# Scaling the edge features of a graph network's third layer on VectorE instead of GpSimd

## The chip, the cores and the metric

One core of one Trainium2 chip runs the whole kernel, four graph layers one after another. The metric is the device time of one execution in microseconds. Before the change the median of three runs is 5574.59 us (5573.2 to 5577.44).

## The reference

Four layers work on 6250 nodes with 64 features and 206,250 edges; after each comes a residual and a layer normalisation. The change touches the third:

```python
def _mlp(h, W, b, gamma, beta):
    h = h @ W + b
    mu = jnp.mean(h, axis=0)
    var = jnp.var(h, axis=0)
    h = (h - mu) * jax.lax.rsqrt(var + EPS) * gamma + beta
    return h * jax.nn.sigmoid(h)
...
msg = _mlp(jnp.concatenate([x[row], edge_attr], axis=1), W1, b1, g1, be1)
sums = jax.ops.segment_sum(msg, col, num_segments=N)
cnt = jax.ops.segment_sum(jnp.ones((msg.shape[0],), msg.dtype), col, num_segments=N)
agg = sums / jnp.maximum(cnt, 1.0)[:, None]
return _mlp(jnp.concatenate([x, agg], axis=1), W2, b2, g2, be2)
```

The mean and the variance run over all edges, so the messages need two passes over the edges: one for `h` and its moments, one for the normalisation, the Silu (`h * sigmoid(h)`) and the sum by destination node.

## The kernel before, in words

Edges are sorted by destination and cut into 403 groups of 512, each as four sub-blocks (`SUB`) of 128. The first pass of the third layer (semaphores `e1_`) computes `h` for each group and writes it to `h_edges` in DRAM, together with a 0/1 matrix (`W` = 24 columns for each sub-block) that says to which node of a window of 24 each edge belongs. At its end VectorE works out one scale and one shift per feature (`bn_scale`, `bn_shift`).

The second pass (`e2_`, from L1623) is the stage of the change. It works on pairs of groups, 202 in all, the last with one group alone. For a pair p:

- SyncE loads both groups, 352 KB, into one of eight slots of `h` (L1657); it waits until the pair eight back is summed.
- GpSimd multiplies by the scale, one instruction for each group, `h` into one of four slots of `hs` (L1676). It waits for the landing and for the Silu of the pair four back, which frees the slot.
- VectorE adds the shift in place, one instruction for the pair (L1701).
- ScalarE takes the Silu, `hs` into one of two slots of `msg` (L1745). It waits until the pair two back is summed.
- TensorE multiplies the messages with the 0/1 matrices into one of two PSUM banks `e_s` (L1767).
- VectorE adds each group's 24 columns into `acc` at a place that it reads from a table into registers (L1709, L1715).

VectorE's order is written out by hand: in its step for pair p it waits for the sums of p, adds the first group, shifts pair p + 2, adds the second group. Each engine has a loop of its own with its turns unrolled over `TURN` = 8 pairs; `rounds` and `peeled` are the helpers that lay the turns out (L40, L47), `done(n)` is the count to wait for once pair n is through. Tables of ScalarE's functions are loaded by an instruction that the compiler puts ahead of the Silu in a loop body. The `general` branches run only for inputs that don't fit the windows, and these do; both branches are in the program.

Of the kernel before, what the change touches and what calls it, by code (L numbers as in the profile page):

```python
def build(nc, P, out, E):
# [5 lines left out]
    ALU, ACT, AX = mybir.AluOpType, mybir.ActivationFunctionType, mybir.AxisListType  # L7

    N, D = out.shape
# [4 lines left out]
    SUB, LANES = 4, 128  # L14
    GE = SUB * LANES
    NG = -(-E // GE)
# [4 lines left out]
    W = 24  # L21
# [10 lines left out]
    CR = 4  # L32
# [3 lines left out]
    def done(n):  # L36

        return n + (1 + CR)

    def rounds(eng, step, total, unroll):  # L40
        with eng.Fori(0, total // unroll) as i:
            for k in range(unroll):
                step(i, k)
        for k in range(total % unroll):
            step(total // unroll, k)
# [15 lines left out]
    h_edges = dram("h_edges", (NG, LANES, SUB * REC))  # L61
# [17 lines left out]
    with whole:  # L79
# [76 lines left out]
        def by_flag(eng, general, dense):  # L156
            outside_some = eng.value_load(flag[0:1, 0:1], min_val=0, max_val=1)
            with eng.If(outside_some):
                general()
            with eng.Else():  # L160
                dense()
# [22 lines left out]
        with ExitStack() as c:  # L184
# [19 lines left out]
            block = c.enter_context(stage_block(own))  # L204
# [21 lines left out]
            @block.sync  # L226
            def _(sp):
                sp.dma_start(dst_i[:, :], P["dst_l"]).then_inc(s_dst, 16)
                sp.dma_start(idx0[:, :], group_cols(P["src_l"], 0, RING)).then_inc(s_pre, 16)
                sp.dma_start(src_i[:, :], P["src_l"]).then_inc(s_src, 16)  # L230
                sp.wait_ge(cleared, 4)
                for to, of in loads:
                    sp.dma_start(to, of).then_inc(s_load, 16)
                past = NP + W - N - 1
                sp.dma_start(counts[:, N + 1:NP + W, :].rearrange("p d h -> p (d h)"), czero[:, 0:past * HI]).then_inc(s_zero, 16)
                sp.wait_ge(s_zero, 16)
                sp.wait_ge(s_load, len(loads) * 16)
# [182 lines left out]
        with ExitStack() as c:  # L420
# [16 lines left out]
            msg = sb("l0_msg", [128, 2, SUB, 1 + D], ctx=c)  # L437
# [3 lines left out]
            ps_s = c.enter_context(nc.psum_tensor("l0_ps_s", [128, 512], fp32))  # L441
# [1179 lines left out]
                nc.vector.tensor_tensor(bn_shift[:, :], mean[:, :], row_be1[:, :], ALU.add)  # L1621

        with ExitStack() as c:  # L1623
            PAIRS, TURN, SLOTS_H = (NG + 1) // 2, 8, 8
            sem, own = stage_semaphores(c, "e2_")
            s_h = [sem(f"h{k}") for k in range(SLOTS_H)]
            scaled, shifted, message, summed, added, pe_turn = (sem(n) for n in ("scaled", "shifted", "message", "summed", "added", "pe_turn"))
# [11 lines left out]
            def groups_of(p):  # L1639
                return 1 if isinstance(p, int) and 2 * p + 1 == NG else 2  # L1640

            def values(k, q):
                return h[:, k, q, 0:SUB * D].rearrange("p (s f) -> p s f", f=D)

            @block.sync
            def _(sp):
                def general():
                    gen.sync(sp, lambda g: sp.dma_start(h[:, 0, 0, :], h_edges[bass.ds(g, 1)].rearrange("a p r -> (a p) r")).then_inc(gen_h, 16))

                def windows():  # L1650
                    def step(i, k):
                        p = i * TURN + k
                        if not isinstance(p, int) or p >= SLOTS_H:
                            sp.wait_ge(summed, done(p - SLOTS_H))
                        p = sp.snap(p) if not isinstance(p, int) else p
                        n = groups_of(p)
                        sp.dma_start(h[:, k, 0:n, :], h_edges[bass.ds(p * 2, n)].rearrange("q p r -> p q r")).then_inc(s_h[k], 16)  # L1657
                    peeled(sp, step, PAIRS, TURN)

                by_flag(sp, general, windows)  # L1660

            @block.gpsimd
            def _(pool):
                def general():
                    pool.sem_inc(scaled, 1)

                def windows():
                    pool.sem_inc(scaled, CR)

                    def step(i, k):  # L1670
                        p = i * TURN + k
                        n = groups_of(p)
                        pool.wait_ge(s_h[k], (i + 1) * 16)
                        pool.wait_ge(message, done(p - 4))
                        for q in range(n):
                            last = nc.gpsimd.tensor_tensor(hs[:, k % 4, q * SUB:(q + 1) * SUB], values(k, q), scale_bc, ALU.mult)  # L1676
                        last.then_inc(scaled, 1)
                    rounds(pool, step, PAIRS, TURN)

                by_flag(pool, general, windows)  # L1680

            @block.vector
            def _(dve):
                def general():
                    def make(g):
                        dve.wait_ge(gen_h, (g + 1) * 16)
                        nc.vector.tensor_tensor(hs[:, 0, 0:SUB], values(0, 0), scale_bc, ALU.mult).then_inc(gen_scaled, 1)
                        dve.wait_ge(gen_scaled, g + 1)
                        nc.vector.tensor_tensor(hs[:, 0, 0:SUB], hs[:, 0, 0:SUB], shift_bc[:, 0:SUB], ALU.add).then_inc(gen_shifted, 1)
                    gen.vector(dve, make)  # L1690

                def windows():
                    dve.sem_inc(shifted, CR)
                    dve.sem_inc(added, 1)

                    def shift(i, k):
                        i, k = i + k // TURN, k % TURN
                        p = i * TURN + k
                        n = groups_of(p)
                        dve.wait_ge(scaled, done(p))  # L1700
                        nc.vector.tensor_tensor(hs[:, k % 4, 0:n * SUB], hs[:, k % 4, 0:n * SUB], shift_bc[:, 0:n * SUB], ALU.add).then_inc(shifted, 1)  # L1701
                    for k in range(2):
                        shift(0, k)

                    def step(i, k):
                        p = i * TURN + k
                        n = groups_of(p)
                        ahead = not isinstance(i, int) or p + 2 < PAIRS
                        _, starts = nc.values_load_multi_w_load_instructions(  # L1709
                            base[0:1, bass.ds(p * 2, n)], engines=[mybir.EngineType.DVE], min_val=0, max_val=N,  # L1710
                            skip_runtime_bounds_check_because=SAFE)
                        dve.wait_ge(summed, done(p))
                        for q in range(n):
                            dve.wait_ge(added, p * 2 + q + 1)
                            nc.vector.tensor_tensor(acc[0:D, bass.ds(starts[q], W)], acc[0:D, bass.ds(starts[q], W)],  # L1715
                                                    ps_s[k % 2][0:D, q * W:(q + 1) * W], ALU.add).then_inc(added, 1)
                            if q == 0 and ahead:
                                shift(i, k + 2)

                    turns = (PAIRS - 3) // TURN  # L1720
                    with dve.Fori(0, turns) as i:
                        for k in range(TURN):
                            step(i, k)
                    for k in range(PAIRS - turns * TURN):
                        step(turns + k // TURN, k % TURN)

                by_flag(dve, general, windows)

            @block.scalar
# [20 lines left out]
            @block.tensor  # L1750
            def _(pe):
                def general():
                    gen.tensor(pe)

                def windows():
                    pe.sem_inc(summed, CR)

                    def step(i, k):
                        p = i * TURN + k
                        if not isinstance(p, int) or p >= 2:  # L1760
                            pe.wait_ge(added, 2 * (p - 1) + 1)
                        pe.wait_ge(message, done(p))
                        pe.sem_inc(pe_turn, 1)
                        for q in range(groups_of(p)):
                            for s in range(SUB):
                                at = SUB * D + s * W
                                last = nc.tensor.matmul(ps_s[k % 2][0:D, q * W:(q + 1) * W], msg[:, k % 2, q * SUB + s, :], h[:, k, q, at:at + W],  # L1767
                                                        start=s == 0, stop=s == SUB - 1)
                        last.then_inc(summed, 1)
                    peeled(pe, step, PAIRS, TURN)  # L1770

                by_flag(pe, general, windows)
# [300 lines left out]
```

## Time and profile before

| | before |
|---|---|
| median of three runs | 5574.59 us |
| the profiled execution | 5587.96 us |
| its span | 5586.1 us |
| mean granted TensorE clock | 0.738 |
| TensorE busy in the span | 3938.7 us (71%) |
| VectorE | 2704.2 us (48%) |
| ScalarE | 2030.7 us (36%) |
| GpSimd | 3482.5 us (62%) |
| DMA traffic | 863.01 MB, mean 154 GB/s |

All rows come from the one profiled execution; its time stands beside its span because the difference lies around the span. Busy shares are averages over stages that differ: the stage of the change is a stretch of less than a tenth of the span near its end. Times in rows count from the span's start. PE is TensorE, PEld its weight loads, DVE is VectorE, ACT ScalarE, POOL GpSimd, SP SyncE. A q behind an engine's name is its sequencer.

### The profile page before, as it was taken

What the parts mean: (1) busy time and instruction counts of PE and PEld (TensorE: products, weight loads), DVE (VectorE), ACT (ScalarE), POOL (GpSimd) and SP (SyncE); (2) the same over time, 40 slices, a digit from 0 to 9 for tenths busy, and PEclk for the clock granted to TensorE, in tenths of its full rate; (3) what the DMA queues carried; (4) which work ended last, traced back from release to release, by engine and by line L of the source; (5) the groups of instructions that cost most, each with busy time, mean ns of one, the idle gap of its engine ahead of it and who ended that gap; (6) DMA issues with size and microseconds to landing.
All of it is one profiled execution on the core that took longest, in us unless ns stands there. A gap on an engine that the chain in (4) does not pass through costs nothing. (4 is left out here: it accounts for less than half of the span.)

```text
span 5586.1 us, 114369 instructions
## 1 busy us (share of the span) xinstructions
PE 3938.7 (71%) x27939; PEld 3125.8 (56%) x28140; DVE 2704.2 (48%) x10121; ACT 2030.7 (36%) x4324; POOL 3482.5 (62%) x3638
## 2 busy tenths in 40 slices
PE   5887888888887887989755555555555555488778
PEld 3555555555555553988644444444444444488678
DVE  6666766676666664333333333333333333355543
ACT  4666666666666663112111111111111111133421
POOL 6777777777777770000277777777777777688500
PEclk9999999999999995999855555555555555555589
DMA  3333333333333331878656565656566565455377
GB/s 90 99 102 99 102 99 100 101 100 101 99 101 100 99 97 56 335 282 321 219 168 168 168 168 159 176 158 175 161 170 166 167 170 157 129 167 166 103 289 287
DMA packets 744101, 863.01 MB, mean 154 GB/s; under 512 B 470730, under 2 KB 575643, under 8 KB 718651
## 3 DMA queue, kind: packets, MB, share of 16 engines
q1 hardware_dynamic: 626558, 751.31, 41.9%
q0 software_dynamic: 103168, 105.85, 9.5%
q10 hardware_dynamic: 14078, 3.21, 0.3%
q14 instruction: 272, 2.23, 0.1%
q8 instruction: 25, 0.41, 0.0%
HBM read 583.56 MB, written 276.43 MB: 154 GB/s over the span
## 5 line engine op out<-in xcount | busy, mean ns | idle before, releaser
L180 POOL DMA_INDIRECT e_rows<-tab_t,e_idx x1612 | 1551.4, 962 | 1093.4 <-DMA e_idx<-in_src_l 610.4
L180 POOL DMA_INDIRECT l_comb<-in_x_rows,l_idx x1612 | 1578.8, 979 | 518.6 <-issue 486.4
L1521 PE MATMUL e_p<-w_e1e,e_att 64*128 64x64 f32 x3224 | 785.2, 422 | 657.4 <-DVE e_h L1580 552.2
L1521 PEld LDWEIGHTS e_p<-w_e1e,e_att 64*128 64x128 f32 x3224 | 716.6, 325 | 726.5 <-issue 726.5
L1580 DVE TENSOR_TENSOR e_h<-e_p,e_rows 128x256 f32<-128x256 f32 x403 | 170.6, 423 | 1402.3 <-DMA e_rows<-tab_t,e_idx 1398.5
L1550 ACT ACTIVATE e_sq<-e_h 128x256 f32<-128x256 f32 x403 | 168.0, 417 | 1735.8 <-DVE e_h L1580 1735.8
L581 DVE TENSOR_SCALAR l_hot_key<-l_iota_k,keys 128x392 bf16<-128x392 f16 x1612 | 543.3, 337 | 0.0
L1529 PE MATMUL e_b<-ident_b,e_blk 128*128 128x128 bf16 x2401 | 294.9, 312 | 327.7 <-ACT e_turned_b L1539 327.7
L696 PE MATMUL l_ps_c<-l_hot_key,l_hot_lane 128*128 128x512 bf16 x1411 | 454.1, 393 | 79.2 <-DVE l_hot_key L581 64.5
L727 PEld LDWEIGHTS l_ps_m<-w_m,l_hid 81*128 81x128 f32 x3224 | 445.2, 203 | 77.4 <-ACT l_hid L814 28.9
L711 PE MATMUL l_ps_t<-ident,l_comb 128*88 128x128 f32 x1612 | 262.7, 287 | 286.5 <-DMA l_comb<-in_x_rows,l_idx 284.3
L727 PE MATMUL l_ps_m<-w_m,l_hid 81*128 81x128 f32 x3224 | 462.3, 290 | 0.0
L798 ACT CAST l_chunk_counts<-l_ps_c 128x784 bf16<-128x784 f32 x403 | 327.3, 812 | 370.9 <-PE l_ps_c L696 363.9
L1529 PEld LDWEIGHTS e_b<-ident_b,e_blk 128*128 128x128 bf16 x2401 | 249.6, 161 | 356.7 <-issue 350.9
L1092 PE MATMUL gs_ps<-y,gs_blocks 128*128 128x192 bf16 x4802 | 419.9, 248 | 41.6 <-DMA gs_blocks<-counts 41.3
L720 PE MATMUL l_ps_h<-l_comb_t,l_w_all 128*80 128x512 f32 x806 | 448.2, 639 | 0.0
L580 DVE TENSOR_SCALAR l_hot_lane<-l_iota_k,keys 128x128 bf16<-128x128 f16 x1612 | 432.8, 269 | 17.9 <-issue 12.8
L1092 PEld LDWEIGHTS gs_ps<-y,gs_blocks 128*128 128x128 bf16 x4802 | 407.7, 142 | 45.1 <-issue 42.0
L1767 PE MATMUL e_s<-e_h,e_msg 128*64 128x24 f32 x3224 | 368.6, 281 | 90.6 <-ACT e_msg L1745 69.6
L609 DVE TENSOR_TENSOR l_win_counts<-l_win_counts,l_chunk_counts 128x392 bf16 x1209 | 430.3, 356 | 1.7 <-DVE l_win_counts L598 0.2
L1676 POOL TENSOR_TENSOR e_hs<-e_h,bn_scale 128x256 f32<-128x256 f32 x403 | 349.9, 894 | 108.4 <-ACT e_msg L1745 81.1
L1767 PEld LDWEIGHTS e_s<-e_h,e_msg 128*64 128x64 f32 x3224 | 355.1, 225 | 104.7 <-issue 104.5
(252 smaller groups left out, 5271.8 us busy)
## 6 DMA issues: line engine op xcount, KB each, us to landing
gs_blocks<-counts SPq DMA_DIRECT2D x98, 1568.0 KB, 8.3
counts<-l_win_counts SPq DMA_DIRECT2D x403, 294.0 KB
e_blk<-counts SPq DMA_DIRECT2D x49, 1568.0 KB
turned_counts<-e_turned_b SPq DMA_DIRECT2D x49, 1568.0 KB
r_blocks<-turned_counts SPq DMA_DIRECT2D x49, 1568.0 KB, 8.4
h_edges<-e_h SPq DMA_DIRECT2D x403, 176.0 KB
e_h<-h_edges SPq DMA_DIRECT2D x201, 352.0 KB
e_att<-in_att_t SPq DMA_DIRECT2D x403, 128.0 KB, 2.7
```

Source lines behind the costliest of these rows:

```text
L180: nc.gpsimd.indirect_dma_start(out=to[:, k, s, 0:D], out_offset=None, in_=tab, in_offset=bass.IndirectOffsetOnAxis(ap=idx[:, at:at + 1], a ...
L580: nc.vector.tensor_scalar(hot_lane[:, k % 2, s, :], iota_k[:, 0:LANES], lane, None, ALU.is_equal)
L581: last = nc.vector.tensor_scalar(hot_key[:, k % 2, s, 0:KEYS], iota_k[:, :], key, None, ALU.is_equal)
L609: nc.vector.tensor_tensor(to, to, chunk_counts[:, m, s - 1, :], ALU.add).then_inc(piled, 1)
L696: last = nc.tensor.matmul(ps_c[:, s, :], hot_lane[:, k % 2, half * 2 + s, :], hot_key[:, k % 2, half * 2 + s, :], start=True, stop=True)
L720: nc.tensor.matmul(ps_h[k % 2][0:H, :], w_all[:, k, :], comb_t[:, k, :], start=True, stop=True).then_inc(hidden, 1)
L727: last = nc.tensor.matmul(ps_m[:, s * 2 * D:(s + 1) * 2 * D], hid[0:H + 1, k % 2, s * 128:(s + 1) * 128], w_m2[:, :], start=True, stop=True)
L1092: last = nc.tensor.matmul(run.ps[k % 2][:, 0:parts], run.stationary(k, h), run.y3[:, h, 0:parts], start=h == 0, stop=not itself and h == H ...
L1521: last = nc.tensor.matmul(ps_p[k % 2][:, s * D:(s + 1) * D], att[:, k, s * LANES:(s + 1) * LANES], w_e1e[:, :], start=True, stop=True)
L1529: last = nc.tensor.transpose(ps_b[j % 2][:, n * LANES:(n + 1) * LANES], blk[:, :, j * BATCH + n], ident_b[:, :])
L1676: last = nc.gpsimd.tensor_tensor(hs[:, k % 4, q * SUB:(q + 1) * SUB], values(k, q), scale_bc, ALU.mult)
L1767: last = nc.tensor.matmul(ps_s[k % 2][0:D, q * W:(q + 1) * W], msg[:, k % 2, q * SUB + s, :], h[:, k, q, at:at + W], start=s == 0, stop=s ...
```

## The change

The scaling goes from GpSimd to VectorE, still one instruction for each group, and GpSimd has no work left in this stage. VectorE's step for pair p is now: add the first group of p, scale both groups of p + 2, add the second group of p, shift p + 2. The wait for the landing of `h` moves with the scaling. `TURN` is 16 instead of 8, so that each loop turn is unrolled over 16 pairs; the slots of `h` stay eight, so their index becomes `k % SLOTS_H`, and `landed` gives the count of landings to wait for.

```diff
-            PAIRS, TURN, SLOTS_H = (NG + 1) // 2, 8, 8
+            PAIRS, TURN, SLOTS_H = (NG + 1) // 2, 16, 8
...
+            def landed(i, k):
+
+                return (i * (TURN // SLOTS_H) + k // SLOTS_H + 1) * 16
...
-                        sp.dma_start(h[:, k, 0:n, :], h_edges[bass.ds(p * 2, n)].rearrange("q p r -> p q r")).then_inc(s_h[k], 16)
+                        sp.dma_start(h[:, k % SLOTS_H, 0:n, :], h_edges[bass.ds(p * 2, n)].rearrange("q p r -> p q r")).then_inc(s_h[k % SLOTS_H], 16)
...
-            @block.gpsimd
-            def _(pool):
...
-                    def step(i, k):
-                        p = i * TURN + k
-                        n = groups_of(p)
-                        pool.wait_ge(s_h[k], (i + 1) * 16)
-                        pool.wait_ge(message, done(p - 4))
-                        for q in range(n):
-                            last = nc.gpsimd.tensor_tensor(hs[:, k % 4, q * SUB:(q + 1) * SUB], values(k, q), scale_bc, ALU.mult)
-                        last.then_inc(scaled, 1)
-                    rounds(pool, step, PAIRS, TURN)
...
+                    def scale(i, k):
+                        i, k = i + k // TURN, k % TURN
+                        n = groups_of(i * TURN + k)
+                        dve.wait_ge(s_h[k % SLOTS_H], landed(i, k))
+                        for q in range(n):
+                            last = nc.vector.tensor_tensor(hs[:, k % 4, q * SUB:(q + 1) * SUB], values(k % SLOTS_H, q), scale_bc, ALU.mult)
+                        last.then_inc(scaled, 1)
...
                     for k in range(2):
+                        scale(0, k)
                         shift(0, k)
...
                             if q == 0 and ahead:
-                                shift(i, k + 2)
+                                scale(i, k + 2)
+                        if ahead:
+                            shift(i, k + 2)
```

On VectorE, one step of the loop before (the add of the first group of a pair, the shift of the pair two on, the add of the second group, the register load for the next step):

```order
L1715 TENSOR_TENSOR acc<-acc,e_s 64x24
L1700 REGISTER_ALU
L1701 TENSOR_TENSOR e_hs<-e_hs,bn_shift 128x512
L1714 REGISTER_ALU
L1715 ISA
L1715 TENSOR_TENSOR acc<-acc,e_s 64x24
L1709 ISA
L1709 TENSOR_LOAD base
```

The same step with the change:

```order
L1709 TENSOR_TENSOR acc<-acc,e_s 64x24
L1686 TENSOR_TENSOR e_hs<-e_h,bn_scale 128x256 x2
L1708 REGISTER_ALU
L1709 ISA
L1709 TENSOR_TENSOR acc<-acc,e_s 64x24
L1693 REGISTER_ALU
L1694 TENSOR_TENSOR e_hs<-e_hs,bn_shift 128x512
L1703 ISA
L1703 TENSOR_LOAD base
```

The two scalings stand between the adds, and the shift has moved behind the second add, ahead of the register load.

On GpSimd, the beginning and the end of its loop body in this stage, as the difference between the two programs:

```order
-L41 ISA
-L1674 ISA
-L1676 ISA
-L1676 TENSOR_TENSOR e_hs<-e_h,bn_scale 128x256 x2
...
-L41 REGISTER_ALU
-L41 COMPARE_AND_BRANCH
-L1676 TENSOR_TENSOR e_hs<-e_h,bn_scale 128x256 x3
```

The whole loop is gone from GpSimd. Counted in the built programs, VectorE's loop body of this stage goes from 84 instructions to 199.

## Rows read from the trace of the kernel before

**Rows 1.** Timeline, start and end: start us, duration us, engine, line, operation, [idle before, releaser].

```profile
4829.38 1.20 DVE L1701 TENSOR_TENSOR e_hs<-e_hs,bn_shift 128x512 f32<-128x512 f32 x1 [18.52 <-POOL e_hs L1676]
4832.72 1.46 PEld L1767 LDWEIGHTS e_s<-e_h,e_msg 128*64 128x64 f32 x13 [26.66 <-issue]
...
5266.15 0.17 DVE L1715 TENSOR_TENSOR acc<-acc,e_s 64x24 f32 x1 [0.38 <-PE e_s L1767]
```

**Rows 2.** Busy time in a stretch: PE, PEld, DVE, ACT, POOL, clock, DMA share, GB/s.

```profile
4835.00:5264.00 429.00, 364.34 (x3188) 350.95 (x3188) 223.09 (x599) 153.58 (x223) 342.85 (x395) 0.50 0.57 163
```

**Rows 3.** Timeline of the steady part, some 20 us around one turn of the loop.

```profile
4950.06 1.87 PE L1767 MATMUL e_s<-e_h,e_msg 128*64 128x24 f32 x16
...
4951.36 1.28 ACT L1745 ACT_TABLE_LOAD   x1 [1.45 <-DVE e_hs L1701]
...
4953.40 3.49 PEld L1767 LDWEIGHTS e_s<-e_h,e_msg 128*64 128x64 f32 x32 [1.59 <-issue]
...
4963.29 1.86 POOL L1676 TENSOR_TENSOR e_hs<-e_h,bn_scale 128x256 f32<-128x256 f32 x2 [0.15 <-ACT e_msg L1745]
4963.33 1.78 PEld L1767 LDWEIGHTS e_s<-e_h,e_msg 128*64 128x64 f32 x16 [0.23 <-issue]
...
4965.45 0.17 DVE L1715 TENSOR_TENSOR acc<-acc,e_s 64x24 f32 x1 [0.80 <-PE e_s L1767]
4965.56 1.02 DVE L1701 TENSOR_TENSOR e_hs<-e_hs,bn_shift 128x512 f32<-128x512 f32 x1
...
4966.62 0.63 ACT L1745 ACTIVATE e_msg<-e_hs 128x512 f32<-128x512 f32 x1 [1.39 <-DVE e_hs L1701]
...
4967.36 1.78 PEld L1767 LDWEIGHTS e_s<-e_h,e_msg 128*64 128x64 f32 x16 [0.23 <-issue]
...
4968.69 1.28 ACT L1745 ACT_TABLE_LOAD   x1 [1.45 <-DVE e_hs L1701]
4969.59 0.17 DVE L1715 TENSOR_TENSOR acc<-acc,e_s 64x24 f32 x1 [0.91 <-PE e_s L1767]
4969.70 0.69 DVE L1701 TENSOR_TENSOR e_hs<-e_hs,bn_shift 128x512 f32<-128x512 f32 x1
```

**Rows 4.** Lines L1745, L1676, L1709, L1721: durations in ns (min/median/max), idle by releaser.

```profile
L1745 ACT ACT_TABLE_LOAD  x25: 1283/1283/1283, 4830.7 to 5246.0; - x25
...
  issue: 27.3, 2
...
L1709 DVEq TENSOR_LOAD <-base x202: 315/528/543, 4831.4 to 5265.6; - x101
...
L1721 DVEq FUSED_REGOPS  x24: 85/85/92, 4831.3 to 5230.3; - x24
```

**Rows 5.** Timeline of VectorE at the end of the third layer's first loop.

```profile
4803.51 0.42 DVE L1584 TENSOR_TENSOR e_sum_q<-e_sum_q,e_sq 128x256 f32<-128x256 f32 x1
4803.84 0.42 DVE L1587 TENSOR_TENSOR e_sum_h<-e_sum_h,e_h 128x256 f32<-128x256 f32 x1
```

**Rows 6.** Timeline of VectorE in the first layer's loop, and line L598's idle time.

```profile
226.13 0.18 DVE L613 TENSOR_TENSOR l_win_counts<-l_win_counts 128x49 bf16<-128x49 bf16 x1
230.09 0.39 DVE L598 MEMSET l_win_counts<- 128x392 uint32 x1 [3.78 <-issue]
...
  issue: 164.2, 48
```

**Rows 7.** DMA queues (packets, MB, share): 266.5 to 306.9; 4900 to 5240; whole span.

```profile
q14 instruction: 5, 0.04, 0.3%
...
q1 hardware_dynamic: 42611, 56.47, 58.0%
...
q14 instruction: 272, 2.23, 0.1%
```

**Rows 8.** VectorE between the jump, the fourth and the fifth of such transfers: busy, clock, DMA.

```profile
307.60:318.35 10.75, 5.49 (x24) 0.91 0.33 90
318.35:333.10 14.75, 11.70 (x51) 0.95 0.41 108
```

More of the change, by code:

```diff
@@ L1656, in step @@
                         n = groups_of(p)
-                        sp.dma_start(h[:, k, 0:n, :], h_edges[bass.ds(p * 2, n)].rearrange("q p r -> p q r")).then_inc(s_h[k], 16)
+                        sp.dma_start(h[:, k % SLOTS_H, 0:n, :], h_edges[bass.ds(p * 2, n)].rearrange("q p r -> p q r")).then_inc(s_h[k % SLOTS_H], 16)
                     peeled(sp, step, PAIRS, TURN)
                 by_flag(sp, general, windows)
-            @block.gpsimd
-            def _(pool):
[L1664 to L1668, printed above, removed]
-                    def step(i, k):
-                        p = i * TURN + k
-                        n = groups_of(p)
-                        pool.wait_ge(s_h[k], (i + 1) * 16)
-                        pool.wait_ge(message, done(p - 4))
-                        for q in range(n):
-                            last = nc.gpsimd.tensor_tensor(hs[:, k % 4, q * SUB:(q + 1) * SUB], values(k, q), scale_bc, ALU.mult)
-                        last.then_inc(scaled, 1)
-                    rounds(pool, step, PAIRS, TURN)
-                by_flag(pool, general, windows)
             @block.vector
@@ L1692, in windows @@
                 def windows():
-                    dve.sem_inc(shifted, CR)
+                    for s_ in (scaled, shifted):
+                        dve.sem_inc(s_, CR)
                     dve.sem_inc(added, 1)
+                    def scale(i, k):
[5 more added lines that the diff above has]
+                        last.then_inc(scaled, 1)
                     def shift(i, k):
@@ L1766, in step @@
                                 at = SUB * D + s * W
-                                last = nc.tensor.matmul(ps_s[k % 2][0:D, q * W:(q + 1) * W], msg[:, k % 2, q * SUB + s, :], h[:, k, q, at:at + W],
+                                last = nc.tensor.matmul(ps_s[k % 2][0:D, q * W:(q + 1) * W], msg[:, k % 2, q * SUB + s, :], h[:, k % SLOTS_H, q, at:at + W],
                                                         start=s == 0, stop=s == SUB - 1)
```

## The prediction

> **What bounds the kernel now.** I read the page's slices first and then only the stretch that the change touches. The third layer's second loop runs from the first matmul on `e_s` at 4832.72 us to the last add into `acc` at 5266.15 us [rows 1], 433 us of the 5586 us span; nothing outside it is edited. In the stage's steady part no engine is full: of 429 us TensorE is busy 364, GpSimd 343, VectorE 223, ScalarE 154, the granted clock is 0.50 all through (the 1.2 GHz level), and the DMA engines are at 0.57 [rows 2]. So a chain of waits, not an engine, must set the pace, and the timeline shows which.
>
> Follow one pair of groups in the steady rhythm [rows 3]. Weight loads start at 4963.33; the add of that pair starts at 4965.45, 2.12 us later; 0.11 us on VectorE starts the shift of the pair two further on (4965.56, 1.02 us); ScalarE starts its Silu at 4966.62 (0.63 us); TensorE starts that pair at 4967.36. The ring is TensorE(p), add(p), shift(p+2), Silu(p+2), TensorE(p+2): 2.12 + 0.11 + 1.02 + 0.04 + 0.63 + 0.11 = 4.03 us for two pairs, and 4967.36 - 4963.33 = 4.03. Two such rings, of even and of odd pairs, are interleaved. VectorE idles 0.80 us ahead of each add because the matmuls have to end first; TensorE alone needs 1.74 us a pair when it runs without gaps (3.49 us for 32 weight loads, [rows 3]). GpSimd (4963.29, 1.86 us for two scalings) waits 0.15 us each time, but for the Silu of the pair four back, whose slot it overwrites; its result is read several us later. GpSimd is busy, yet off the ring.
>
> Once in eight pairs ScalarE loads its table again: 1.28 us, standing in the ring at 4951.36 and 4968.69 [rows 3]. From load to load is 17.33 us, against 4 x 4.03 = 16.12 without it. There are 25 such loads [rows 4], one per turn of ScalarE's loop.
>
> **What the change does to the ring.** Removed: 403 scalings on GpSimd, nothing of them on the ring. With them goes their overlap with the shift: 1.02 us where GpSimd's scaling ran beside it, 0.69 us where GpSimd stood idle (4969.70, [rows 3]). Gain 0.33 us per ring turn.
>
> Added: two scalings of 128x256 on VectorE, between the first add and the second, and the second add now ahead of the shift. Both are on the ring. Operations of that shape on VectorE with two SBUF inputs take 0.42 us and start 0.33 to 0.34 us after each other [rows 5]; I take 0.34. From first add to shift is then 0.11 + 0.34 + 0.34 + 0.11 (the second add, as short as the first; the wait for the scalings ends beneath it) = 0.90 instead of 0.11. Ring: 2.12 + 0.90 + 0.69 + 0.04 + 0.63 + 0.11 = 4.49 us.
>
> The new wait for the landing of `h` stands ahead of the scaling, and the add and shift queue behind it; the loads are issued eight pairs early as before, and GpSimd waited for them only at the start (27.3 us, two times, [rows 4]), so I cost it at nothing. If that cover went, each late load would stop both rings. The register load ahead of each add (0.53 us, [rows 4]) fits into VectorE's idle 0.80 us now. Step length on VectorE is 0.90 + 0.69 = 1.6 us, under the 2.25 us per pair, so it still fits; bounds are nothing and the full reading, in the rivals below.
>
> Twice the turn: ScalarE loads its table once in 16 pairs. A turn of 16 pairs is 8 x 4.49 + 1.28 = 37.2 us against 2 x 17.33 = 34.67 us: +2.5 us, times 202/16 = 12.6, is +32 us. At the start scale and shift end sooner (the first shift took 1.20 us beside GpSimd, [rows 1]): -1 us. Sum without anything else: **+31 us**.
>
> **The longer loop body on VectorE.** Body lengths come from counting the built program: VectorE's body in this loop has 84 instructions before and 199 after. In the first layer VectorE's body has 309, and each time it jumps back the engine stands still: the last operation starts at 226.13, the next one at 230.09 with 3.78 us idle and no releaser but "issue" [rows 6]; in all 164.2 us at 48 places, 3.4 us each. In one such turn five transfers run on the instruction queue; in 340 us of the loop in question only the data queue is listed, and no instruction queue [rows 7]. Here VectorE jumps back without a gap: 0.91 us idle before the add at 4969.59, as elsewhere [rows 3]. The bodies of 90 and 94 instructions elsewhere show no such stall. So somewhere between 94 and 309 a body stops being kept, and 199 is between.
>
> Where it flips: 272 of these transfers carry 2.23 MB, 8 KB each [rows 7]. Of the five, two fall in mid-turn, 14.75 us and 51 VectorE operations apart [rows 8], which in the built program is 128 instructions. I read that as blocks of 128 and a crossing of a block's edge at each. The soonest of these packets starts 0.3 us after the body's 54th instruction has run; allowing for the delay the edge is at the 53rd to 55th. The body of 309 lies in three blocks, those of 90 and 94 in one or two. Counted forward from there (branches to the next instruction left out, as no row shows them), the edges in the new body of 199 are 16 later: at the 69th to 71st and the 197th to 199th. The closing branch is the 199th. The body most likely reaches into a third block by a hair, and then is fetched anew in each of the 11 jumps (12 turns, the last falls through).
>
> Price of one: after the odd pair's add VectorE needs 1.1 us to the jump (0.90 to the shift, then register steps of under 0.1 us each), 3.4 us for the fetch, and 0.95 us to its next add (the register load's 0.53 and some more such steps, [rows 4]; an estimate). The odd pair's add is itself 1.87 us, one pair's matmuls [rows 3], after the even pair's. Together 7.3 us. In the turn's first pair the add is anyway late by the table load: 0.90 + 0.69 + 0.04 + 1.28 + 0.63 + 0.11 + 2.12 = 5.8 us. So 1.5 us is left over, 1.9 if the rings stand evenly apart. DMA is busier here (0.57 against 0.33 to 0.41, [rows 2, 8]), so a fetch may take longer; I take 2.0 us, bounds 1.4 and 3. Times 11: **+22 us**, from 15 to 33.
>
> By a rule of the Trainium skill, page Runtime: NRT & Kernel Launch, section Instruction fetch mechanics, an engine other than TensorE keeps 512 instructions, fetched in blocks of 256, and a taken jump stalls only when its target is outside the two blocks held. A body of 199 then never stalls, and the sum stays at +31 us; that is the first rival. The rows differ from it on the size of a transfer, 8 KB and 128 instructions apart.
>
> Sum: +31 + 22 = +53 us. Against the profiled execution's 5588 us that is 5641 us; it lay 13.4 us over the median of the timed runs, 5574.6, so I forecast 5627 us.
>
> **Rivals.**
> - *No refetch.* The edge falls one or two instructions behind the closing branch. For it: the margin is three instructions, and blocks not run between the two loops could shift it. Against it: the count above. Time 5574.6 + 31 = 5606 us.
> - *Not slower: the scalings cost half.* At the ring's multiply, if VectorE took a 128x256 scaling in 0.17 us instead of 0.34, the ring is 4.15 us, a turn 34.5 us against 34.67, and with the start the time is 5571 us. It decides from 0.18 us a scaling down. For it: the multiply with a broadcast scale is not among VectorE's operations of this stage, so no row shows it. Against it: two-input operations of this shape take 0.42 us [rows 5]. Refetches would bring it back to about 5593.
> - *The register load comes out from under the shift.* If it starts only when the shift ends, VectorE's step is 1.6 + 0.10 + 0.53 + 0.25 = 2.5 us a pair, more than 2.33, and the stage is VectorE-bound: 202 x 2.47 = 499 us against 470: 5635 us, with refetches 5657. For it: the load stands behind the shift in the order now, where it stood behind the last add. Against it: the next add came 0.80 us after the last one in the rows of before, and a load of 0.53 us plus its register steps would not have left it there had it not started before that add ended.
>
> **Chances.** Forecast with refetch 0.50 (its own range 5616 to 5640), no refetch 0.32, register load exposed 0.08, half-price scalings 0.06, anything else 0.04. A measurement of this kernel tells about 0.2%, 11 us, from no change. Faster needs the third rival and more: 0.04. Same 0.05, slower 0.91. The range runs from below the no-refetch case to near the register-load one: 5596 to 5650.
>
> **What would show it.** In the new profile the shift should take 0.69 us everywhere, a scaling 0.42, two pairs on TensorE 4.5 us; 12 table loads; the stage about 485 us long. With refetch, VectorE shows 11 idle times put down to "issue" of over 3 us and the instruction queue about 55 more transfers. A ring near 4.0 us, or scalings under 0.3 us, would make the whole sum wrong; gaps of TensorE waiting for DMA would mean that a load is late.

## The result and the profile after

The changed kernel takes 5600.16 us (median; 5590.51 to 5606.81) against 5574.59 us. The recorded ratio is 1.0048, 95% interval 1.0037 to 1.0059 (the two medians alone give 1.0046). It is slower, inside the range, but by 26 us where 53 were forecast. Of the cases that the prediction named, "no refetch" (5606 us) is the one that happened.

The busy times over the span, first line of the page's first part and two lines of its second:

```profile
PE 3925.9 (70%) x27939; PEld 3120.3 (56%) x28140; DVE 2797.6 (50%) x10524; ACT 2015.9 (36%) x4311; POOL 3115.6 (56%) x3235
...
DVE  6676766667666664333333333333333333566743
...
POOL 5777777777777770000277777777777777100000
```

GpSimd lost 367 us of work (3482.5 before) and VectorE gained only 93 (2704.2 before): 403 scalings keep VectorE busy for 150 us, and its 202 shifts went from 186 to 140 us without GpSimd beside them. A sum of busy time would have called this a gain.

The same stretch of the second loop as in [rows 2], columns as there:

```profile
4835.00:5264.00 429.00, 339.22 (x2960) 328.24 (x2959) 291.61 (x925) 128.70 (x195) 0.00 (x0) 0.50 0.54 154
```

TensorE ran 2960 matmuls in it instead of 3188, at the same granted clock of 0.50, and no engine is full here either. The timeline at the loop's start and in its steady part (start us, duration us, engine, line, operation, idle before and releaser):

```profile
4799.01 0.22 DVE L1621 TENSOR_TENSOR bn_shift<-e_mean,row_be 128x64 f32<-128x64 f32 x1
4802.92 5.52 SPq L1661 DMA_DIRECT2D e_h<-h_edges  x8
4807.10 0.76 DVE L1686 TENSOR_TENSOR e_hs<-e_h,bn_scale 128x256 f32<-128x256 f32 x2 [7.87 <-DMA e_h<-h_edges]
4807.89 0.69 DVE L1694 TENSOR_TENSOR e_hs<-e_hs,bn_shift 128x512 f32<-128x512 f32 x1
...
4810.73 1.46 PEld L1763 LDWEIGHTS e_s<-e_h,e_msg 128*64 128x64 f32 x13 [16.28 <-issue]
...
4828.51 3.59 PEld L1763 LDWEIGHTS e_s<-e_h,e_msg 128*64 128x64 f32 x32 [0.83 <-issue]
...
4830.64 0.17 DVE L1709 TENSOR_TENSOR acc<-acc,e_s 64x24 f32 x1 [1.05 <-PE e_s L1763]
4830.74 0.74 DVE L1686 TENSOR_TENSOR e_hs<-e_h,bn_scale 128x256 f32<-128x256 f32 x2
4831.41 0.17 DVE L1709 TENSOR_TENSOR acc<-acc,e_s 64x24 f32 x1
4831.52 0.69 DVE L1694 TENSOR_TENSOR e_hs<-e_hs,bn_shift 128x512 f32<-128x512 f32 x1
4832.24 0.63 ACT L1741 ACTIVATE e_msg<-e_hs 128x512 f32<-128x512 f32 x1 [1.99 <-PE e_s L1763]
...
4832.94 3.59 PEld L1763 LDWEIGHTS e_s<-e_h,e_msg 128*64 128x64 f32 x32 [0.84 <-issue]
```

Follow one ring: weight loads start at 4828.51 and 4832.94, two pairs and 4.43 us apart. Between the adds of 4830.64 and 4831.41 stand the two scalings; the shift starts 0.88 us after the first add (0.11 before the change, [rows 3]) and takes 0.69 us instead of 1.02. The row of the Silu (4832.24) names TensorE as its releaser, but the shift whose result it reads ended at 4832.21, 0.03 us ahead of it, and the pair whose slot it overwrites was summed before 4830.64. VectorE's lines in this loop:

```profile
L1686 DVE TENSOR_TENSOR e_hs<-e_h,bn_scale x403: 407/408/426, 4807.1 to 5273.1; 128x256 f32<-128x256 f32 x135
...
L1694 DVE TENSOR_TENSOR e_hs<-e_hs,bn_shift x202: 426/692/694, 4807.9 to 5273.6; 128x512 f32<-128x512 f32 x101
...
L1741 ACT ACT_TABLE_LOAD  x12: 1283/1283/1283, 4808.7 to 5218.3; - x12
```

Twelve table loads, (5218.3 - 4808.7) / 11 = 37.24 us apart. And what VectorE waits for in the loop, with the instruction queues' share of the DMA traffic of that stretch, 4815 to 5256 us:

```profile
DVE acc L1709 <- PE e_s L1763: 138.1, 178, 2.5
DVE acc L1709 <- issue: 3.2, 12, 0.3
...
q14 instruction: 2, 0.02, 0.0%
```

None of the "issue" waits is over 0.3 us, and q14, the instruction queue of [rows 7], moved two packets. There is no refetch.

Set side by side in the profiled executions (5587.96 us before, 5600.16 after), the difference of 12.2 us splits so:

| stretch | before, us | after, us | difference |
|---|---|---|---|
| up to the end of `bn_shift` | 4810.9 | 4799.2 | -11.6 |
| from there to the first matmul on `e_s` | 21.9 | 11.5 | -10.4 |
| first matmul to last add into `acc` | 433.4 | 465.7 | +32.3 |
| from there to the end | 319.9 | 321.9 | +1.9 |

Nothing in front of the first line's end is edited, and in nine of the eleven kernels that follow this point lies at 4795 to 4805 us; the profiled execution of before was a long one, so the first line's gain is not the change's. (The change does reach the front of the execution, with a loss; that comes with GpSimd's experiment below.) The other lines make +23.8 us, or 1.0043, inside the interval of the timed runs.

### The profile page after: what moved, and what is told of

Its sections match the earlier page's. It is cut to its first block and busy times, and to the rows that moved or that the text cites. A ratio compares the mean times of both kernels' runs of the same rounds, so it can differ in the third digit from the quotient of the medians.

```text
span 5598.4 us, 113823 instructions
## 1 busy us (share of the span) xinstructions
PE 3925.9 (70%) x27939; PEld 3120.3 (56%) x28140; DVE 2797.6 (50%) x10524; ACT 2015.9 (36%) x4311; POOL 3115.6 (56%) x3235
## 5 line engine op out<-in xcount | busy, mean ns | idle before, releaser
L580 DVE TENSOR_SCALAR l_hot_lane<-l_iota_k,keys 128x128 bf16<-128x128 f16 x1612 | 433.5, 269 | 18.0 <-issue 13.5
L711 PEld LDWEIGHTS l_ps_t<-ident,l_comb 128*88 128x88 f32 x1612 | 157.4, 125 | 370.9 <-DMA l_comb<-in_x_rows,l_idx 355.0
```

The lines of the kernel that those rows point to most:

```text
L580: nc.vector.tensor_scalar(hot_lane[:, k % 2, s, :], iota_k[:, 0:LANES], lane, None, ALU.is_equal)
L711: last = nc.tensor.transpose(ps_t[k % 2][0:COMB, s * 128:(s + 1) * 128], comb[:, k, s, :], ident[:, :])
```

## The experiments

Two readings had to be told apart for each of three things: what slows the loop (the ring), why nothing was fetched anew, and where the 10 us at the start come from. All ratios are against the kernel before on the same chip. "Loop" is first matmul on `e_s` to last add into `acc`, "start" is end of `bn_shift` to first matmul, and "turn" is the mean distance of two table loads of ScalarE. "Primed" is one small GpSimd multiply put behind its last gather; "increments" are instructions on VectorE that raise a semaphore nothing waits for, put ahead of its loop to move the loop's place in the program.

| kernel | ratio, 95% interval | loop, us | start, us | turn, us |
|---|---|---|---|---|
| before | 1 | 433.4 | 21.9 | 17.31 (8 pairs) |
| changed | 1.0048 (1.0037 to 1.0059) | 465.7 | 11.5 | 37.24 (16) |
| changed, 8 pairs a turn | 1.0072 (1.0055 to 1.0089) | 483.5 | 11.8 | 19.30 (8) |
| GpSimd scales, 16 a turn | 0.9972 (0.9961 to 0.9983) | 418.3 | 23.0 | 33.42 (16) |
| before, GpSimd primed | 0.9985 (0.9975 to 0.9995) | 433.4 | 12.8 | 17.31 (8) |
| the two above together | 0.9956 (0.9944 to 0.9969) | 417.9 | 12.3 | 33.38 (16) |
| changed, 12 increments | 1.0048 (1.0031 to 1.0065) | 466.0 | 11.8 | 37.26 (16) |
| scalings off the ring | 0.9916 (0.9892 to 0.9941) | 387.7 | 11.2 | 31.00 (16) |
| off the ring, 24 a turn | 0.9900 (0.9884 to 0.9917) | 383.3 | 11.3 | 45.97 (24) |
| changed, 24 a turn | 1.0042 (1.0026 to 1.0059) | 460.4 | 11.8 | 55.19 (24) |
| same, 50 increments | 1.0066 (1.0049 to 1.0083) | 472.4 | 12.4 | 56.63 (24) |
| same, 178 increments | 1.0091 (1.0075 to 1.0108) | 472.1 | 24.6 | 56.66 (24) |
| before, first layer shifted | 1.0022 (1.0013 to 1.0032) | 433.5 | 22.4 | 17.30 (8) |

**Each half of the change alone: scalings on VectorE with 8 pairs a turn, and 16 pairs a turn with the scalings on GpSimd.**

```diff
-            PAIRS, TURN, SLOTS_H = (NG + 1) // 2, 16, 8
+            PAIRS, TURN, SLOTS_H = (NG + 1) // 2, 8, 8
```

> Scaling on VectorE as in the changed kernel, but eight pairs in a turn. Theory (the ring on VectorE is 4.43 to 4.47 us for two pairs, a table load adds its 1.28 us once a turn, and no refetch is in play): a turn of 8 pairs is 4 x 4.45 + 1.28 = 19.1 us, first matmul to last add about 480 us against 466 of the changed kernel; 13 more table loads at 1.2 us, so about 15 us slower than the changed kernel, near 1.0075 of before. Rival (the table load hides in the longer ring's slack): same 466 us and no more than 3 us from the changed kernel.

For the other half the kernel before gets `TURN` 16 and the slot index `k % SLOTS_H`.

> Scaling stays on GpSimd, the turn is 16 pairs on all engines. Theory (ring 4.03 us, table load once in 16 pairs): 8 x 4.03 + 1.28 = 33.5 us a turn against 34.67, 433 - 15 = 418 us from first matmul to last add, time 0.9973 of before. Rival (the doubled turn itself costs, by fetches of the longer code): 433 us or more, ratio 1.000 or above.

Measured: 1.0072 and a loop of 483.5 us for the first, 0.9972 and 418.3 us for the second. The scalings cost 50 us of loop (47 with 16 pairs a turn), the longer turn gives 15 (GpSimd) or 18 (VectorE) back. The change is two edits of opposite sign.

**The scalings off the ring.** The same instructions on the same engine in another order: VectorE scales pair p + 3 behind the second add.

```diff
                             if q == 0 and ahead:
-                                scale(i, k + 2)
-                        if ahead:
-                            shift(i, k + 2)
+                                shift(i, k + 2)
+                        if not isinstance(i, int) or p + 3 < PAIRS:
+                            scale(i, k + 3)
```

> The changed kernel with VectorE's step in another order: add first group of p, shift p + 2, add second group of p, scale both groups of p + 3 (one pair further ahead, with scale(0, 2) ahead of the loop). The scalings are still VectorE's, but stand behind the second add, off the ring TensorE(p), add(p), shift(p + 2), Silu(p + 2), TensorE(p + 2). Theory (the +32 us are the two scalings and the second add standing on the ring): ring 2.12 + 0.11 + 0.69 + 0.04 + 0.63 + 0.11 = 3.70 us per two pairs against 4.45, close to what TensorE needs for two pairs without gaps (3.49 to 3.74), turn of 16 pairs 8 x 3.7 + 1.3 = 31 us against 37.2, first matmul to last add 380 to 395 us against 466, start 11 to 12 us as in the changed kernel; time over before 0.985 to 0.989. Rival (VectorE's own step sets the pace: waits, register steps and the register load of 0.53 us come out from under its work): period stays at 2.2 us or more a pair, loop 445 to 470 us, ratio 1.001 to 1.005.

Timeline of this kernel (columns as above):

```profile
4939.76 20.29 PE L1764 MATMUL e_s<-e_h,e_msg 128*64 128x24 f32 x174
...
4943.64 0.17 DVE L1710 TENSOR_TENSOR acc<-acc,e_s 64x24 f32 x1 [0.34 <-PE e_s L1764]
4943.75 0.69 DVE L1694 TENSOR_TENSOR e_hs<-e_hs,bn_shift 128x512 f32<-128x512 f32 x1
4944.36 0.17 DVE L1710 TENSOR_TENSOR acc<-acc,e_s 64x24 f32 x1
4944.45 0.74 DVE L1686 TENSOR_TENSOR e_hs<-e_h,bn_scale 128x256 f32<-128x256 f32 x2
4944.47 0.63 ACT L1742 ACTIVATE e_msg<-e_hs 128x512 f32<-128x512 f32 x1 [1.26 <-DVE e_hs L1694]
4945.44 0.17 DVE L1710 TENSOR_TENSOR acc<-acc,e_s 64x24 f32 x1 [0.25 <-PE e_s L1764]
...
4947.34 0.17 DVE L1710 TENSOR_TENSOR acc<-acc,e_s 64x24 f32 x1 [0.34 <-PE e_s L1764]
...
4835.00:5200.00 365.00, 341.12 (x2982) 329.78 (x2982) 289.81 (x934) 130.16 (x198) 0.00 (x0) 0.50 0.64 178
```

The first adds of 4943.64 and 4947.34 are two pairs apart: 3.70 us, the sum to the hundredth. But the first line shows TensorE in an unbroken run of 174 matmuls, and the last line, the busy time of a stretch, has it at 341 of 365 us (VectorE 290). So here TensorE's own pace and the ring come out alike, the 3.70 us don't tell them apart, and this way there is little left to gain. VectorE does exactly the work of the changed kernel, in 78 us less. So VectorE's load never was the price; the place of the scalings was. The rival, that the steps of VectorE's sequencer set the pace, falls. At 0.9916 this kernel beats both.

**Does GpSimd's first operation explain the start?** In the kernel before, with one GpSimd multiply of 128x64 into scratch added after its last gather of the third layer's first loop:

```diff
                 for k in range(NG % RING):
                     step(NG // RING, k)
+                nc.gpsimd.tensor_tensor(primed[:, :], row_g1[:, :], row_g1[:, :], ALU.mult)
```

> The kernel before with one small multiply on GpSimd (128x64, result unused) behind the last gather of the loop ahead. Theory (GpSimd needs some 8 us to begin its first arithmetic after a long run of gathers: its first scaling starts at 4827.94 although the first load had landed when its sequencer passed the wait at 4819.38): the 8 us move under the loop ahead and its closing arithmetic; from the end of bn_shift to the first matmul 13 to 14 us instead of 21.9, ratio 0.9985. Rival (the 8 us are loads that land late, all eight at once): 21 to 22 us, ratio 1.000.

The first scaling of the kernel before, its first load, and the first of GpSimd's sequencer steps of L1674, which waits for that load:

```profile
4814.32 5.40 SPq L1657 DMA_DIRECT2D e_h<-h_edges  x8
...
L1674 POOLq FUSED_REGOPS  x25: 43/43/53, 4819.4 to 5236.5; - x25
...
4827.94 6.40 POOL L1676 TENSOR_TENSOR e_hs<-e_h,bn_scale 128x256 f32<-128x256 f32 x8 [26.97 <-issue]
```

and the same of the primed one:

```profile
4792.52 0.28 POOL L1510 TENSOR_TENSOR e_primed<-row_g 128x64 f32<-128x64 f32 x1 [7.22 <-issue]
...
4798.77 30.14 SPq L1659 DMA_DIRECT2D e_h<-h_edges  x18
...
4803.28 8.90 POOL L1678 TENSOR_TENSOR e_hs<-e_h,bn_scale 128x256 f32<-128x256 f32 x11 [10.47 <-DMA e_h<-h_edges]
```

From first load to first scaling it is 13.6 us before and 4.5 us primed; in the changed kernel, where VectorE scales, 4.2. The releaser says it too: before it was "issue", not the DMA, and the sequencer had passed the wait for the first load at 4819.4, 8.5 us ahead of the scaling. GpSimd's first arithmetic after a stretch of gathers alone started some 9 us late. In the primed kernel the multiply itself stands idle for 7.22 us, where the end of the first loop hides it. The loop itself stayed at 433.4 us. Why GpSimd needs this time no run shows.

The changed kernel has no GpSimd arithmetic behind these gathers, and it doesn't get rid of the time: it turns up at the front of the execution. The instruction of L244 there, which prepares a constant, in the kernel before and in the changed one:

```profile
1.30 0.29 POOL L244 TENSOR_SCALAR_AFFINE_SELECT ident<-ident 128x128 f32<-128x128 f32 x1 [0.24 <-POOL ident L242]
...
11.35 2.64 POOL L244 TENSOR_SCALAR_AFFINE_SELECT ident<-ident 128x128 f32<-128x128 f32 x1 [10.29 <-issue]
```

It waits 9.9 to 10.9 us in all eight kernels whose last work on GpSimd is a gather, and 0.2 to 0.5 us in all five whose last work there is a scaling. That the state of GpSimd is carried from one execution to the next is the plain reading; no run tested it by itself. VectorE's first clearing of `l_win_counts` in the first layer starts at 71.14 us instead of 67.22, so 3.9 us of it reach other engines; how much of that is left at the end the spread of single profiles hides.

Then both gains of the GpSimd version together:

> Two edits that each paid alone, together: scale on GpSimd as before, 16 pairs to a turn, and one 128x64 multiply of GpSimd after its last gather of the third layer's first loop, into scratch that nothing reads. If the two gains are independent: loop 418 us (as with 16 pairs a turn alone), start 13 us (as with the multiply alone, against 22 to 23), ratio 0.9972 - 0.0015 = 0.9957 or a little under, since 9 to 10 us of start is 0.17%. Rival (the priming gain was not the start but chance): 0.997.

0.9956, loop 417.9, start 12.3: they add up, as expected.

**Why was nothing fetched anew?** First, 12 increments of a semaphore that nothing waits for were put ahead of VectorE's loop in the changed kernel, so that the body of 199 could not miss its third block "by a hair".

```diff
                     dve.sem_inc(added, 1)
+                    for _ in range(12):
+                        dve.sem_inc(padding, 1)
```

> The changed kernel with 12 increments of an unused semaphore on VectorE ahead of its loop, so that the same body of 199 instructions begins 12 instructions later in the code. Theory (the body now ends just short of a block's edge, and a body in three blocks is fetched anew at each jump): the body reaches some ten instructions into a third block, VectorE stands 3.2 to 3.6 us at each of 11 jumps, some 55 more transfers on the instruction queue, and the stage is 15 to 33 us longer than 466 us; ratio about 1.009. Rival (a body of 199 is kept wherever it lies): 466 us, no extra transfers, ratio 1.0048.

Nothing moved: 1.0048, every jump 0.31 to 0.34 us from the branch to the sequencer's next instruction. My theory fell. A body in three blocks of 128 is kept. Next, the changed kernel with 24 pairs a turn, whose body has 296 instructions:

> The changed kernel with 24 pairs to a turn of the loop; VectorE's body has 296 instructions instead of 199. Without refetch: two pairs in 4.45 us as in the changed kernel, a turn of 24 pairs 12 x 4.45 + 1.5 = 55 us, 9 table loads instead of 12, first matmul to last add 462 us (466 in the changed kernel), ratio 1.004. Theory A (a body is fetched anew when it is longer than what is kept, and the limit lies between 199 and 296): a gap of 3.3 us or so between VectorE's jump and its next instruction at each of 7 jumps, five transfers on the instruction queue per turn as in the first layer, and 1.5 to 2 us of it left over at each jump behind the table load: loop 473 to 478 us, ratio 1.006 to 1.007. Theory B (the limit lies above 296, near the first layer's 309, or depends on something else there): jumps of 0.3 us, no more than a few such packets in the loop, 462 us.

Again jumps of 0.31 to 0.35 us, 1.0042, and a loop 5 us shorter by four table loads fewer. The body of 309 in the first layer is only 13 instructions longer. Its edges, by the prediction's count, are at the 54th, 182nd and 309th or 310th, so it reaches, or just fails to reach, a fourth block; the body of 296 has its edges at the 70th and 198th. So either length or place decides, and that can be tried in both directions: push the 296 into a fourth block, and pull the 309 out of it.

> The changed kernel with 24 pairs to a turn (VectorE's body of 296 instructions, which showed no refetch) and 50 increments of a semaphore that nothing waits for on VectorE ahead of its loop, so that the body starts 50 instructions later in the program. By the count of the prediction the edges of the transferred blocks of 128 then lie at the body's 20th, 148th and 276th instruction, and the body of 296 lies in four blocks instead of three (edges at 70 and 198). Theory A (position decides: the first layer's body of 309 is refetched because it reaches into one block more than is kept): now the gap of 3.3 us between jump and next instruction appears at each of 7 jumps, with five transfers on the instruction queue per turn, loop 473 to 478 us instead of 460, ratio 1.0065 to 1.007. Theory B (length decides, with the limit between 296 and 309, or something else of the first layer's loop): jumps of 0.3 us, loop 462 us, ratio 1.0042 to 1.0045.

> The kernel before with 108 increments of a semaphore that nothing waits for on VectorE ahead of its loop in the first layer, whose body of 309 instructions is fetched anew at every jump. The body starts 108 instructions later, so that the edges of the blocks of 128 move from its 54th, 182nd and 309th or 310th instruction to its 74th and 202nd: three blocks for certain. Theory A (position decides): the gaps of 3.2 to 3.6 us at 47 jumps shrink to 0.3 us, the instruction queue carries some 230 packets less over the whole execution, and the first layer's loop, where TensorE is busy for 1517 of 1850 us, gets shorter by anything between nothing and 47 x 3.1 = 146 us; ratio 0.975 to 1.000. Theory B (length decides, 309 is too long wherever it lies): gaps and packets stay, ratio 1.000 to 1.001 (the increments themselves take some 3 us once).

The kernel with 50 increments, VectorE's waits and the queues over 4815 to 5256 us, and three rows of its timeline:

```profile
q14 instruction: 37, 0.30, 0.2%
...
DVE acc L1711 <- issue: 5.9, 11, 3.3
...
4986.18 0.69 DVE L1696 TENSOR_TENSOR e_hs<-e_hs,bn_shift 128x512 f32<-128x512 f32 x1
4986.80 3.49 PEld L1765 LDWEIGHTS e_s<-e_h,e_msg 128*64 128x64 f32 x32 [1.84 <-issue]
...
4990.48 0.17 DVE L1711 TENSOR_TENSOR acc<-acc,e_s 64x24 f32 x1 [3.61 <-PE e_s L1765]
```

and the same place in the kernel with 24 pairs and no increments:

```profile
q14 instruction: 2, 0.02, 0.0%
...
4972.49 0.69 DVE L1694 TENSOR_TENSOR e_hs<-e_hs,bn_shift 128x512 f32<-128x512 f32 x1
...
4973.55 3.49 PEld L1763 LDWEIGHTS e_s<-e_h,e_msg 128*64 128x64 f32 x32 [2.35 <-issue]
...
4975.67 0.17 DVE L1709 TENSOR_TENSOR acc<-acc,e_s 64x24 f32 x1 [2.50 <-PE e_s L1763]
```

Thirty-five packets more, five for each of seven jumps, and 3.0 to 3.9 us from the branch to the next instruction. The releaser of the add is still given as TensorE, but the add starts 3.68 us after the weight loads where 2.12 would do (4975.67 - 4973.55): VectorE came 1.56 us late to sums that were ready, and the shift and the matmuls behind it are late by as much. In the profile only the longer wait (3.61 against 2.50 us) and the queue betray it. Instructions and waits are otherwise the same; place alone turned the refetch on.

In the first layer, place alone turned it off. VectorE in the kernel before with 108 increments ahead of that loop, at the jump (compare [rows 6]), its issue waits there, and the instruction queue over the whole execution (compare [rows 7]):

```profile
233.03 0.18 DVE L616 TENSOR_TENSOR l_win_counts<-l_win_counts 128x49 bf16<-128x49 bf16 x1
233.48 0.39 DVE L601 MEMSET l_win_counts<- 128x392 uint32 x1 [0.28 <-issue]
...
  issue: 14.5, 48
...
q14 instruction: 39, 0.31, 0.0%
```

The stall is 0.28 us instead of 3.78, 164.2 us of idle time became 14.5, and 233 of 272 packets are gone. Yet the time rose by 0.22%. The first layer's loop shows why nothing came of it. VectorE's largest wait and GpSimd's over 200 to 2000 us, in the kernel before:

```profile
DVE acc L628 <- PE l_ps_s L736: 305.8, 245, 2.8
...
POOL l_comb L180 <- issue: 427.6, 1402, 0.3
```

and with the refetches gone:

```profile
DVE acc L631 <- PE l_ps_s L739: 544.8, 351, 2.1
...
POOL l_comb L180 <- issue: 430.9, 1413, 0.3
```

GpSimd, which issues the gathers, is busy for 1368 of those 1800 us and spends the other 428 between two gathers, never over 0.3 us at a time: it is full in both kernels. VectorE's freed time went into waiting for TensorE, which waits for gathers (its waits for them rose from 228 to 349 us between 300 and 1900 us). The kernel lost 12 us in the timed runs. Five of them are the increments themselves. The first work of VectorE behind them waits 5.28 us, and 0.23 us in the kernel before:

```profile
73.89 0.71 DVE L568 MEMSET l_win_counts<- 128x784 uint32 x1 [5.28 <-issue]
```

The rest is open. From first to last jump that loop took 1914 us before and 1918 now; in the other kernels, with that layer untouched, it took 1904 to 1912. The granted clock there went up, from 0.95 to 0.99, so it isn't that.

What counts as a block was still open: blocks of 256 would explain these too. The Trainium skill (page Runtime: NRT & Kernel Launch, section Instruction fetch mechanics) has two blocks of 256 instructions held by an engine. Moving the body of 296 by another 128 leaves the edges of blocks of 128 where they were and changes the phase of blocks of 256.

> As the kernel with 24 pairs to a turn and 50 increments on VectorE ahead of its loop, but 178 increments: the body of 296 starts another 128 instructions later. Edges of blocks of 128 then fall at the same places, the body's 20th, 148th and 276th instruction; but if blocks of 256 are what counts, their edges change phase, from 20 and 276 to 148 alone. Theory A (three blocks of 128 are kept): the body reaches into a fourth, gaps of 3 to 3.9 us at each of 7 jumps and five transfers each, loop 472 us, ratio 1.0065. Theory B (two blocks of 256 are kept, as the Trainium skill, page Runtime: NRT & Kernel Launch, section Instruction fetch mechanics, has it): the body lies in two such blocks, jumps of 0.3 us, loop 461 to 462 us, ratio 1.0045 to 1.005 (the increments take some 5 us once where nothing hides them).

Over 4815 to 5256 us in this kernel:

```profile
q14 instruction: 37, 0.30, 0.2%
...
DVE acc L1711 <- PE e_s L1765: 124.3, 168, 4.2
```

Jumps of 3.0 to 3.9 us, a turn of 56.66 us, loop 472.1. So blocks of 128 it is, as the 8 KB packets of [rows 7] had it, and three of them are kept across a jump. By the Trainium skill's two blocks of 256 one of the two padded bodies would have been kept, whichever way the edges lie; both are fetched anew, so here the measurement decides against it. The start took 24.6 us instead of 12.4: 128 more increments cost 12 us, 0.095 us each, where I had put 5. In the first layer 108 of them cost 5 us, so one price doesn't hold for both; why is open.

**The best version.** Scalings off the ring and 24 pairs a turn:

> Two edits together: the scalings one pair further ahead, off the ring, and 24 pairs to a turn. VectorE's body of 296 instructions has its edges at the 68th and 196th instruction, so that it is kept and not fetched anew. Two pairs take 3.71 us as with 16 pairs to a turn, a turn of 24 pairs 12 x 3.71 + 1.3 = 45.8 us, 8 table loads instead of 12: loop 387.7 - 4 x 1.3 = 382.5 us, start 11 to 12 us, ratio 0.9907 (5 us or 0.1% under that of 16 pairs to a turn). Rival (a body this long is fetched anew here too): 7 jumps with over 3 us each, loop 390 us or more, ratio 0.992 or more.

0.9900, 5522.9 us against 5574.53 on that chip, loop 383.3, start 11.3, jumps 0.24 us. It differs from the version with 16 pairs by less than the intervals; the loop is 4 us shorter, as the four table loads are worth.

## Why the prediction was right in direction and range, and where it wasn't

- *The ring: right.* 4.49 us forecast, 4.43 measured. Scaling, shift and second add came as worked out (first add to shift 0.88 for 0.90, shift 0.69); most of the six hundredths lie between the Silu's start and the next weight load, 0.70 for 0.74.
- *The turn: right.* 37.2 us forecast, 37.24 measured; 12 table loads; +32 us for the loop, +32.3 measured. The two halves apart confirm both terms.
- *Landing wait and register load: right.* VectorE waited for a landing once, 7.87 us, at the start. The register load stayed hidden; with the scalings off the ring VectorE held a pace of 1.85 us a pair.
- *The start: mis-sized.* -1 us forecast, -10.4 measured. I had priced only the shift that ran beside GpSimd, and read the 27.3 us of [rows 4] as GpSimd's wait for the landing. The row says "issue", a wait for nothing that the profile shows: the first load was issued at 4814.32, its wait was passed at 4819.4, and the scaling started at 4827.94. [Rows 1] had it too, the shift idle for 18.52 us until that scaling. That VectorE's first layer would start 3.9 us later was not in the sum either.
- *The refetch: wrong.* +22 us forecast, nothing measured. The step that failed is "the body most likely reaches into a third block by a hair, and then is fetched anew". Blocks of 128 and the length of a stall (3.4 us) held, and the places of the edges agree with every padded kernel. But I took the third block as one too many because bodies of 90 and 94 in two blocks were kept and 309 was not; the same count puts the third edge of the 309 at its 309th to 311th, and that should have left open that the fourth was the one. 199 instructions cannot reach four blocks wherever they lie.
- *The price of a refetch: too high.* Where one was provoked, the loop grew from 460.4 to 472.4 us over seven jumps, 1.7 us each. (The mean turn grew by only 1.44, because its seven distances between table loads hold six jumps.) I took 2.0, from 1.4 to 3. The other half of the 3.4 us hid behind the table load, as the prediction's working has it. Its range for the case with refetch, 5616 to 5640 us, starts lower than its terms give (5606 + 15 = 5621).
- *Sum.* +31 and +22 forecast; +32.3, -10.4 and 0 came, about +24 with the tail, and 26 in the timed runs. That the time fell near the case "no refetch" is in part luck: without the missed start it would have been some 9 us more.

## What to carry to other kernels

Work that is moved to an idle engine costs what it adds to the ring, not what it adds to the engine: the same 403 scalings cost 47 us between add and shift (465.7 against 418.3) and nothing one step further on (387.7). So ask first what each operation is waited for by, and give it a slot more of lead if it isn't waited for by the ring. Count a loop body's place in blocks as well as its length before a longer turn is taken, and before an engine's stall is removed check that the engine is the one that is full.

## What the runs showed of the hardware that I had not expected

- A loop body on VectorE is fetched anew at every jump when it lies in four blocks of 128 instructions, and kept when it lies in three: 296 instructions either way, by place alone (0.24 to 0.35 us against 3.0 to 3.9 us a jump, five packets of 8 KB). The block count rests on the built program and on one edge read from the trace of before.
- GpSimd's first arithmetic after a long run of indirect gathers starts some 9 us later than a primed one (13.6 against 4.5 us after the first load's issue). A kernel that ends its GpSimd work with gathers shows a like wait, 9.9 to 10.9 us, at L244 in the front of its execution.
- ScalarE loads its table in every turn although the function is the same, and each load is paid in full: two turns of 8 pairs take 1.2 us (2 x 17.31 against 33.42) to 1.4 us (2 x 19.30 against 37.24) longer than one of 16.
- A stall of 3.4 us at each jump, 164 us of idle time in the first layer's loop, was worth nothing that the time shows, and semaphore increments are not free: 108 held VectorE for 5 us there, 128 cost 12 us ahead of the third layer's second loop.
